# Routed experts: weights held still in the gate and up products, and fetched from DRAM for each tile

## The diff under test

The gate and up product now loads each block of 128 weight columns into the array and streams the transposed tokens past it. Its result comes out with the hidden channels on the partitions, which is the layout that the down product needs. The two transposes, their PSUM and the copy out of it are gone, and the pipeline has one stage less. The gate and up weights no longer stay in SBUF: SyncE reads the tile's expert from the table and loads its 128 x 512 floats (256 KB) from DRAM into one of four buffers. TensorE reads the expert only for the down product.

```diff
@@ SyncE
-            sp.dma_start(routed[:, :], d["w_routed"]).then_inc(routed_in, 16)
+            sp.dma_start(routed[:, 0:E * 2 * H], d["w_routed"][:, E * 2 * F:]).then_inc(routed_in, 16)
...
                 sp.dma_start(xtok[:, k % 4, :], x_sorted[ds(row, P), :]).then_inc(tiles_in[k % 4], 16)
+                e = sp.value_load(tile_e[0:1, k:k + 1], min_val=0, max_val=E - 1)
+                if k >= 4:
+                    sp.wait_ge(gur_psum, k - 3)
+                sp.dma_start(w_tile[:, k % 4, :], d["w_routed"][:, ds(e * (2 * F), 2 * F)]).then_inc(weights_in[k % 4], 16)
@@ TensorE
-                e_up = expert(1) if live(k, 1) else None
-                e_down = expert(4) if live(k, 4) else None
...
-                if live(k, 4):
-                    n, e = k - 4, e_down
-                    pe.wait_ge(hT_ready, n + 1)
+                if live(k, 3):
+                    n, v = k - 3, (u - 3) % 2
+                    e = pe.value_load(tile_e[0:1, ds(n)], min_val=0, max_val=E - 1)
+                    pe.wait_ge(hr_ready, n + 1)
...
-                        mm = pe.matmul(out, hT_r[:, u % 2, f * P:(f + 1) * P],
-                                       routed[:, ds(e * (2 * H) + E * 2 * F + f * H, H)], start=(f == 0), stop=(f == 1))
+                        mm = pe.matmul(out, h_r[:, v, f * P:(f + 1) * P],
+                                       routed[:, ds(e * (2 * H) + f * H, H)], start=(f == 0), stop=(f == 1))
                     mm.then_inc(y_r_psum, 1)
-                if live(k, 3):
-                    n, v = k - 3, (u - 3) % 2
-                    pe.wait_ge(hr_ready, n + 1)
-                    if at_least(n, 2):
-                        pe.wait_ge(hT_ready, n - 1)
-                    for f in range(2):
-                        mm = pe.transpose(ybank[v][:, f * P:(f + 1) * P], h_r[:, v, f * P:(f + 1) * P], ident[:, :])
-                    mm.then_inc(hr_turned, 1)
...
-                    pe.matmul(glbank[:, v, :], xt_r[:, v, :], routed[:, ds(e * (2 * F), 2 * F)],
-                              start=True, stop=True).then_inc(gur_psum, 1)
+                    pe.wait_ge(weights_in[(u - 1) % 4], 16 * (quarter(1) + 1))
+                    for f in range(4):
+                        mm = pe.matmul(glbank[:, v, f * P:(f + 1) * P], w_tile[:, (u - 1) % 4, f * P:(f + 1) * P],
+                                       xt_r[:, v, :], start=True, stop=True)
+                    mm.then_inc(gur_psum, 1)
@@ VectorE
-                    dve.wait_ge(hr_turned, n + 1)
-                    if at_least(n, 2):
-                        dve.wait_ge(y_r_psum, n - 1)
-                    dve.tensor_copy(hT_r[:, v, :], ybank[v][:, 0:2 * P]).then_inc(hT_ready, 1)
```

More of the change, by code:

```diff
@@ L198, in build @@
         xt_r = cut(2, P)
-        hT_r = cut(2, 2 * P)
         xtok = cut(4, XROW)
         ytok = cut(4, P)
+        w_tile = routed[:, E * 2 * H:E * 2 * H + 4 * 2 * F].rearrange("p (a f) -> p a f", a=4)
         gat = Carve(3 * B * T)(B, C, H)
@@ L331, in build @@
         tiles_in = [sem(f"tiles_in_{u}") for u in range(4)]
+        weights_in = [sem(f"weights_in_{u}") for u in range(4)]
         ids_ready = sem("ids_ready")
@@ L337, in build @@
         hr_ready = sem("hr_ready")
-        hr_turned = sem("hr_turned")
-        hT_ready = sem("hT_ready")
         y_r_psum = sem("y_r_psum")
@@ L421, in run_tiles @@
                     at(16 * i + 8 + u, u, 4 * i + 2)
-            for k in range(NT, NT + 4):
+            for k in range(NT, NT + 3):
                 at(k, k - NT, NT // 4)
@@ L872, in step @@
                     act.activation(sil[:, (u - 1) % 2, :], glbank[:, (u - 1) % 2, 0:F], ACT.Silu).then_inc(sil_ready, 1)
-                if live(k, 4):
-                    n = k - 4
+                if live(k, 3):
+                    n, v = k - 3, (u - 3) % 4
                     act.wait_ge(y_r_psum, n + 1)
                     if at_least(n, 4):
-                        act.wait_ge(stored[u % 4], 16 * quarter(4))
-                    nc.scalar.copy(ytok[:, u % 4, :], (xbank[:, 0:P] if u % 2 else zbank[:, 2, 0:P])).then_inc(ytok_ready, 1)
+                        act.wait_ge(stored[v], 16 * quarter(3))
+                    nc.scalar.copy(ytok[:, v, :], (xbank[:, 0:P] if v % 2 else zbank[:, 2, 0:P])).then_inc(ytok_ready, 1)
             run_tiles(act, step)
@@ L1090, in _ @@
             pe.wait_ge(sa_ready, B)
-            loaded = {}
             def step(k, u, quarter):
[L1096 to L1101, removed]
-                e_up = expert(1) if live(k, 1) else None
-                e_down = expert(4) if live(k, 4) else None
                 if live(k, 0):
@@ L1108, in step @@
                     pe.transpose(zbank[:, u % 2, 0:P], xtok[:, u % 4, 0:H], ident[:, :]).then_inc(tile_turned, 1)
-                if live(k, 4):
-                    n, e = k - 4, e_down
-                    pe.wait_ge(hT_ready, n + 1)
+                if live(k, 3):
+                    n, v = k - 3, (u - 3) % 2
+                    e = pe.value_load(tile_e[0:1, ds(n)], min_val=0, max_val=E - 1)
+                    pe.wait_ge(hr_ready, n + 1)
                     if at_least(n, 2):
                         pe.wait_ge(ytok_ready, n - 1)
-                    out = xbank[:, 0:P] if u % 2 else zbank[:, 2, 0:P]
+                    out = xbank[:, 0:P] if v else zbank[:, 2, 0:P]
                     for f in range(2):
-                        mm = pe.matmul(out, hT_r[:, u % 2, f * P:(f + 1) * P],
-                                       routed[:, ds(e * (2 * H) + E * 2 * F + f * H, H)], start=(f == 0), stop=(f == 1))
+                        mm = pe.matmul(out, h_r[:, v, f * P:(f + 1) * P],
+                                       routed[:, ds(e * (2 * H) + f * H, H)], start=(f == 0), stop=(f == 1))
                     mm.then_inc(y_r_psum, 1)
-                if live(k, 3):
-                    n, v = k - 3, (u - 3) % 2
-                    pe.wait_ge(hr_ready, n + 1)
-                    if at_least(n, 2):
-                        pe.wait_ge(hT_ready, n - 1)
-                    for f in range(2):
-                        mm = pe.transpose(ybank[v][:, f * P:(f + 1) * P], h_r[:, v, f * P:(f + 1) * P], ident[:, :])
-                    mm.then_inc(hr_turned, 1)
                 if live(k, 1):
-                    n, v, e = k - 1, (u - 1) % 2, e_up
+                    n, v = k - 1, (u - 1) % 2
                     pe.wait_ge(tile_copied, n + 1)
@@ L1633, in step @@
                     if at_least(n, 2):
-                        dve.wait_ge(hr_turned, n - 1)
+                        dve.wait_ge(y_r_psum, n - 1)
                     dve.tensor_tensor(h_r[:, v, :], sil[:, v, :], glbank[:, v, F:2 * F],
```

## The program it belongs to

```python
def _swiglu(x, wg, wu, wd):
    return jax.nn.silu(x @ wg.T) * (x @ wu.T) @ wd.T
...
logits = x @ gate_w.T
top_id = jnp.argmax(logits, axis=-1)
score = jax.nn.sigmoid(jnp.max(logits, axis=-1))
xs = x * score[:, None]

def body(acc, ws):
    wg, wu, wd, e = ws
    xe = jnp.where((top_id == e)[:, None], xs, 0.0)
    return (acc + _swiglu(xe, wg, wu, wd), None)
```

## Baseline

| | before |
|---|---|
| median time | 748.51 us (746.78 to 748.6) |
| span of the profiled execution | 746.4 us |
| its TensorE busy | 545.1 us (73%) |
| its VectorE busy | 586.1 us (79%) |
| its ScalarE busy | 243.9 us (33%) |
| its GpSimd busy | 525.2 us (70%) |
| DMA moved | 22.95 MB |
| 640 to 700 us (tile stage), TensorE busy | 55.92 us of 60 |
| 640 to 700 us, VectorE busy | 36.72 us of 60 |
| 640 to 700 us, granted clock; DMA engines' busy share | 1.00; 0.23 to 0.27 |

### One profiled run, no edit

One profiled execution on the slowest core, in us unless ns is written; L12 is line 12 of the kernel. 1 busy time (PEld: TensorE's weight loads), 2 busy tenths in 40 slices (PEclk: granted clock), 3 DMA queues, 4 the chain that ended last, 5 costly groups with the idle time before them and its releaser, 6 DMA issues.

```text
span 746.4 us, 11158 instructions
## 1 busy us (share of the span) xinstructions
PE 545.1 (73%) x2841; PEld 367.0 (49%) x2842; DVE 586.1 (79%) x1070; ACT 243.9 (33%) x535; POOL 525.2 (70%) x819
## 2 busy tenths in 40 slices
PE   0024455987699999999999987866666664898920
PEld 0024454554367666676667764643433443465510
DVE  7999999786788888888788866488888896665645
ACT  1244443565223333233232322322222222222221
POOL 4456657655599999999999999587777751354545
PEclk9998879995799999999999999977887898999975
DMA  7000000200400000000000000000000001222252
GB/s 275 1 0 1 2 1 16 101 1 0 170 1 0 0 0 0 0 0 0 0 0 0 0 1 0 1 15 14 15 15 14 15 22 46 58 73 64 60 146 100
DMA packets 16987, 22.95 MB, mean 31 GB/s; under 512 B 2741, under 2 KB 13621, under 8 KB 16441
## 3 DMA queue, kind: packets, MB, share of 16 engines
q1 hardware_dynamic: 14072, 17.55, 7.2%
q0 software_dynamic: 2304, 4.74, 2.0%
q10 hardware_dynamic: 576, 0.26, 0.1%
HBM read 15.12 MB, written 7.43 MB: 30 GB/s over the span
## 4 chain that ended last, share of the span: by engine, by line
DVE 28%; POOL 24%; PE 20%; issue 17%; ACT 4%; DMA 2%; SPq 1%; POOLq 1%; DVEq 1%; ACTq 0%
PE glbank L1132 4%; POOL rs L568 4%; DVE arena L1146 3%; POOL x_sorted L652 3%; POOL rs L579 3%; DVE arena L1245 3%; DVE arena L1448 3%; PE zbank L996 2%; POOL arena L609 2%; POOL arena L613 2%; PE zbank L1116 2%; ACT arena L748 2%; DVE spectra L1153 2%; PE xbank L942 2%; DVE arena L1648 1%
## 5 line engine op out<-in xcount | busy, mean ns | idle before, releaser
L1448 DVE TENSOR_TENSOR arena<-zbank,spectra 128x384 f32<-128x384 f32 (+3 forms) x128 | 139.2, 1149 | 15.6 <-PE zbank L996 14.4
L748 ACT ACTIVATE arena<-arena,rs 128x128 f32 (+1 forms) x160 | 66.0, 483 | 169.5 <-POOL rs L584 169.5
L996 PE MATMUL zbank<-arena,const 128*128 128x512 f32 x192 | 92.1, 618 | 5.9 <-DVE arena L1448 5.9
L1008 PEld LDWEIGHTS ybank<-const,arena 128*128 128x128 f32 x768 | 91.8, 194 | 2.8
L1008 PE MATMUL ybank<-const,arena 128*128 128x128 f32 x768 | 91.9, 277 | 0.0
L673 POOL DMA_INDIRECT y_routed<-arena,ids x40 | 38.3, 959 | 50.9 <-ACT arena L878 50.0
L1026 PE MATMUL glbank<-w_glu,arena 128*128 (+1 forms) x256 | 72.4, 405 | 0.0
L1455 DVE TENSOR_TENSOR arena<-arena 128x1152 f32<-128x1152 f32 x32 | 43.5, 1360 | 35.7 <-POOL arena L613 35.7
L899 PE MATMUL zbank<-arena 128*32 128x64 f32 x128 | 19.1, 254 | 64.7 <-POOL arena L553 51.9
L613 POOL TENSOR_TENSOR arena<-arena 128x768 f32<-128x768 f32 x32 | 57.9, 1809 | 3.5 <-DVE arena L1448 0.9
L996 PEld LDWEIGHTS zbank<-arena,const 128*128 128x128 f32 x192 | 37.9, 199 | 41.3 <-issue 39.8
(11 more groups left out here) (223 smaller groups left out, 1338.8 us busy)
## 6 DMA issues: line engine op xcount, KB each, us to landing
routed<-in_w_routed SPq DMA_DIRECT2D x1, 3072.0 KB, 10.3
arena<-x_sorted SPq DMA_DIRECT2D x40, 64.5 KB, 1.9
routed<-in_x SPq DMA_DIRECT2D x1, 2048.0 KB, 10.4
arena<-in_x SPq DMA_DIRECT2D x1, 2048.0 KB, 8.0
arena<-y_routed SPq DMA_DIRECT2D x8, 256.0 KB, 5.0
out<-arena SPq DMA_DIRECT2D x8, 256.0 KB, 2.1
const<-in_const SPq DMA_DIRECT2D x1, 1088.0 KB, 5.0
y_routed<-arena,ids POOLq DMA_INDIRECT x40
```

The source lines that it names most:

```text
L748: act.activation(out[:, c, :], src[:, c, :], ACT.Identity, scale=rs[:, u, 0, c:c + 1], bias=rs[:, u, 1, c:c + 1]).then_inc(done[c == C - 1 ...
L996: mm = pe.matmul(zbank[:, m, :], fwd[m], zn[:, u, :, :], start=True, stop=True)
L1008: mm = pe.matmul(ybank[1 - u][:, c * P:(c + 1) * P], acc[:, 1 - u, m, c * H:(c + 1) * H], inv[:, m, :], start=False, stop=(c == C - 1 and ...
L1448: dve.tensor_tensor(dst.rearrange("p k (c h) -> p k c h", c=n), zbank[:, :, 0:n * H].rearrange("p k (c h) -> p k c h", c=n), sp_d.unsqueez ...
```

## A guess before measuring

SyncE's load queue, 2.28 us plus about 0.05 a tile against TensorE's 1.97, was taken to bound the changed kernel. The last product ending near 725.5, not 711.3, less the shorter tail, gave 13.5 us more: 762 us, range 753 to 771.

## On the chip

Slower: a run takes 1.8% more time than it did.

The kernel after takes 761.69 us (median of four runs, 760.19 to 762.85) beside 748.56 us (746.78 to 749.33) for the kernel before: the ratio is 1.0183, with a 95% interval of 1.0167 to 1.0199.

What follows compares the result with a forecast made beforehand.

Steps and rivals of the forecast that it cites:

- TensorE bounds the kernel before: Gate and up products, fourth to last tile: TensorE makes up nearly all the chain of waits, 1.97 us a tile.
- SyncE needs about 2.33 us a tile, 2.28 and an added wait: SyncE's load queue: a second 1.14 us pair makes 2.28 us a tile, plus about 0.05 us for the wait.
- Its issues end near 723, the last weights land 2 us later, the last product ends near 725.5: Stage end: SyncE's 80 issues take about 93 us; after the last weights land, the product ends near 725.5, not 711.3.
- TensorE gains at most 0.22 us a tile and perhaps nothing: Gate and up product: eight passes cost 1.06 us against 0.86 before; removing two transposes saves 0.22 us a tile.
- The way to a faster kernel: SyncE's second issue costs little, TensorE stays the limit, 741 us: Tile loop: a second issue far cheaper than the first leaves 741 us; chance of faster by over 0.3%: 0.07.
- The DMA engines have room: Per-tile weight loads: the DMA engines are occupied 0.86 us a tile of 2.3.
- The pipeline's shorter end is worth about 1 us: End of the pipeline: VectorE loses a copy and the pipeline a stage, worth about 1 us.

## Afterwards

### Why the prediction was right, and where it was off

The main cause of the slowdown is the time that SyncE's queue takes to issue. Every tile needs a register read from a table, its arithmetic and a load; that takes 1.14 us, and the change asks for it twice. SyncE then needs 2.27 us a tile (88.4 us for 39 tiles), while TensorE needed 1.97 us a tile before. That the issuing and nothing else sets the pace is shown by three kernels. With each weight load cut to 8 KB of its 256 KB, and its read and issue kept, the time stayed at 760.5 us. With the bytes kept and only the table read of the weight load taken out (its address is then fixed), it fell to 743.2 us. With the weights fetched in this way but the old products and transposes kept, it was 762.9 us.

Point by point:

- *TensorE bounds the kernel before.* Right: it was busy 66.2 of 70.9 us over 36 tiles, and SyncE's loads waited 19.3 us for buffers there, and wait for none after.
- *SyncE needs about 2.33 us a tile, 2.28 and an added wait.* Right in kind and nearly in size: 2.27 us measured. A semaphore that has already been reached cost next to nothing, so the 0.05 us for the added wait had no counterpart.
- *Its issues end near 723, the last weights land 2 us later, the last product ends near 725.5.* Two terms missed in opposite ways. The issues ended at 719.5, 3.5 us sooner: 1.1 us because the stage began earlier, the rest the 0.06 us a tile. The last product ended at 724.4, that is 4.9 us after the last issue and not 2.5. It isn't the weights that are waited for. The last token tile is issued at 718.0 and transposed at 720.9; the product of that tile runs in the next step, behind a register load (0.37 us), the down product of an older tile (0.71), the product of the tile before (0.89) and one more down product (0.56). The forecast had put only a landing there. That the total of 762 us came within 0.4 us of the measured 761.7 owes something to these two cancelling. The forecast's own terms, 725.5 less 711.3 less 1 for the tail, add to 13.2 us more and not to its 13.5; the medians differ by 13.1.
- *TensorE gains at most 0.22 us a tile and perhaps nothing.* This step failed. A pass of the new product (128 columns past one block of weights) was priced at the 0.13 us of a pass of the down product, and 1.06 us for eight; it measures 0.89 us for eight, 0.11 us each, against 0.86 us for the old product. With the transposes' 0.22 us that would be a gain of 0.19 us, still within the bound. But with the products changed and the weights left in SBUF (each step then takes those of a fixed expert), the kernel took 732.3 us against 748.1, and TensorE 1.56 us a tile in place of 1.97: a gain of 0.41 us a tile. The bound counted only the transposes. TensorE's idle time fell too, from 0.13 to 0.02 us a tile (4.75 us over 36 tiles, 0.76 us over 37), and some 0.1 us is not broken down; why the idle time went is open. The new products are worth 2% in that kernel, and the fetch hides it.
- *The way to a faster kernel: SyncE's second issue costs little, TensorE stays the limit, 741 us.* The condition didn't hold. Had it held fully, the time could have been as low as the 732.3 us just named; with the table read gone but the second issue and its bytes still there it was 743.2 us.
- *The DMA engines have room.* Right for the time: with 8 KB instead of 256 KB a load, token tiles landed after 1.8 us and the time fell by 1.2 us. With the full loads the engines were 60% busy and, in the kernel with the fetch and the old products, tiles landed after 2.4 us in place of 1.9.
- *The pipeline's shorter end is worth about 1 us.* Right: 1.2 us less between the last gate and up product and the final sum. The kernel with the fetch and the old products took 1.2 us more than the kernel after, and this stretch was 12.8 us there against 11.0; that the tail alone makes the difference was not shown.

Beside the register read, the Trainium skill, page "DMA: Bandwidth & Descriptors", section "Latency and other measured facts", gives a floor of about 600 ns for a `tensor_load`. Here the instruction shows 0.27 us in the median (0.39 us at most) and its arithmetic another 0.15 us, so by these rows it is cheaper, but still dearer than the 0.33 us issue that it serves. The same page of the Trainium skill, section "Issuing engines are not separate DMA queues", says that the time a sequencer takes to initiate a DMA is usually small relative to the DMA itself. The issue alone is 0.33 us here, against the 0.86 us that 256 KB take by estimate at the rate of the 3 MB load (3072 KB in 10.3 us). With the register read that gives its address a load takes 1.1 us of the queue, and that is more than the estimate.

### What to carry to other kernels

Before a transfer is added to every step of a loop, count what its queue already spends on a step, register reads and arithmetic included, and compare the sum with the step: here 2 x 1.14 us stood against 1.97 us, and DMA engines that were 75% idle didn't help. The ring of four buffers didn't help either: SyncE was slower than TensorE from the first tile on, and every further step added the difference. And a chain of waits can name the consumer's own small delays while the producer sets the pace, so look at the spacing of the producer's instructions and whether it ever waits.

### What the runs showed that was not expected

- In the new kernel TensorE's register load of some 0.5 us (0.30 us read, 0.15 us arithmetic, checks) costs nothing or nearly all of itself, by where the sequencer stands. With tiles at hand it runs 0.6 us ahead of the array and steps take 1.54 us; when it is held at the transpose, 0.67 us of idle time follow it. What holds it there is, most likely, the landing of the late tile: the one loaded at 711.31 is transposed at 713.61. With the fetch and the old products, where the register is read ahead of the transpose, the trace shows this wait outright: 34 times, 42.3 us in all. With resident weights the same load cost next to nothing: TensorE was idle 0.76 us in 57.85. The Trainium skill, page "TensorE: Matmul & The Clock Gate", states a queue depth of 64 for TensorE in its table of specifications. The sequencer's lead in this trace agrees with a queue of more than a few instructions; no run here shows its depth.
- With a fixed address, SyncE's issue of the weight load took 0.42 us in the median, against 0.33 us with the address in a register. Leaving out the register saves the read and not the issue.
- Eight passes of 128 columns with eight weight loads (0.89 us) cost hardly more than two passes of 512 with two (0.86 us), at a granted clock of 1.00 in both.
